# A call of GELU and of the exponential on one element, ahead of the first real one of each round

## What was changed

A tile of one element for each of two functions, a semaphore for each, and a helper on ScalarE that applies the function to one element of a constant tile. It is called once a round ahead of the round's first GELU (in the program, behind the transposes' copies for A1) and once ahead of the first exponential of layer 0 (behind three copies that seed the scores). From the second round on, a call waits for the end of the same call of the round before. Nothing else reads the results.

```diff
         gate = sb("gate", [1, 1])
+        spark = {"Exp": sb("spark_exp", [1, 1]), "Gelu": sb("spark_gelu", [1, 1])}
...
+        s_spark = {n: sem("s_spark_" + n) for n in ("Exp", "Gelu")}
...
+            def table_ahead(x, n):
+
+                if not x.known or x.i > 0:
+                    act.wait_ge(s_spark[n], x.count(1, 0))
+                act.activation(spark[n][:, :], ones[0:1, 0:1], {"Exp": ACT.Exp, "Gelu": ACT.Gelu}[n]).then_inc(s_spark[n], 1)
+
...
                 turned(s4, "A1")
+                table_ahead(Strip(i, 0), "Gelu")
                 gelu(s6, 1, 0)
                 turned(s1, "A0")
                 turned(s3, "M0")
...
                 seed(s4, 1, 1)
                 seed(s4, 1, 2)
+                table_ahead(Strip(i, 0), "Exp")
                 exps(s2, 0, 0)
                 v_out(s4, 1)
```

## The program it belongs to

```python
def block(x, L):                      # both layers, cut to what matters
    h = windows(roll(ln(x), (-3, -3)))
    q, k, v = split(h @ qkv_w + qkv_b)
    attn = softmax(q * scale @ k.T + rel_bias + shift_mask)
    x = x + roll(unwindow(attn @ v @ proj_w + proj_b), (3, 3))
    m = gelu(ln(x) @ fc1_w + fc1_b)
    if L == 0:
        m = ln(m)
    return x + m @ fc2_w + fc2_b
```

## Where the time went without the edit

| | |
|---|---|
| time, median of 3 runs (lowest to highest) | 6766.94 us (6766.27 to 6767.63) |
| profiled execution: its time, its span | 6768.22 us, 6766.4 us |
| mean granted TensorE clock | 0.993 |
| TensorE (PE) busy | 6490.4 us, 96% |
| ScalarE (ACT) busy | 5582.5 us, 83% |
| VectorE (DVE) busy | 5373.0 us, 79% |
| GpSimd (POOL) busy | 4507.8 us, 67% |
| chain that ended last, by engine | PE 95%, ACT 3%, issue 1%, DVE 1% |

### Its profile

One profiled execution on the slowest core, in us unless ns is written; L12 is line 12 of the kernel. 1 busy time (PEld: TensorE's weight loads), 2 busy tenths in 40 slices (PEclk: granted clock), 3 DMA queues, 4 the chain that ended last, 5 costly groups with the idle time before them and its releaser, 6 DMA issues.

```text
span 6766.4 us, 288144 instructions
## 1 busy us (share of the span) xinstructions
PE 6490.4 (96%) x97836; PEld 5930.6 (88%) x97836; DVE 5373.0 (79%) x19245; ACT 5582.5 (83%) x11780; POOL 4507.8 (67%) x4612
## 2 busy tenths in 40 slices
PE   6999999999999999999999999999999999999999
PEld 5988888888888888888888888888888888888888
DVE  5878787878888888888888888888888888888786
ACT  4888888888888888888888888888888888888887
POOL 3666666666666666666666666666666666666665
PEclk8999999999999999999999999999999999999998
DMA  2111111111111111111111111111111111111111
GB/s 62 52 48 48 49 48 49 48 49 47 49 47 49 47 49 48 49 48 49 48 49 48 49 48 49 48 50 47 50 47 50 47 49 47 49 48 48 48 48 36
DMA packets 604535, 327.88 MB, mean 48 GB/s; under 512 B 449917, under 2 KB 603903, under 8 KB 604095
## 3 DMA queue, kind: packets, MB, share of 16 engines
q1 hardware_dynamic: 603992, 322.32, 18.2%
q10 hardware_dynamic: 486, 4.82, 0.2%
HBM read 82.89 MB, written 38.54 MB: 18 GB/s over the span
## 4 chain that ended last, share of the span: by engine, by line
PE 95%; ACT 3%; issue 1%; DVE 1%; SPq 0%; DMA 0%; POOL 0%; ACTq 0%; DVEq 0%; POOLq 0%
PE ps L402 21%; PE ps L553 16%; PE ps L499 12%; PE ps L466 9%; PE ps L417 9%; PE ps L420 7%; PE ps L418 7%; PE ps L445 6%; PE ps L523 6%; ACT hid L705 2%; PE ps L560 2%; SPq L294 0%; ACTq L635 0%; DMA wproj<-in_wproj 0%; PE ps L396 0%
## 5 line engine op out<-in xcount | busy, mean ns | idle before, releaser
L975 POOL TENSOR_TENSOR rstdA<-var_epsA,minus_half 98x4 f32<-98x4 f32 x512 | 519.1, 1014 | 1646.4 <-DVE var_epsA L843 1646.3
L874 DVE TENSOR_TENSOR shifted<-ps,negmax 113x392 f32<-113x392 f32 x2048 | 1160.9, 567 | 213.0 <-DVE negmax L870 0.5
L870 DVE TENSOR_REDUCE negmax<-ps 113x8 f32<-113x392 f32 x2048 | 1143.5, 558 | 200.3 <-PE ps L466 200.3
L688 ACT ACTIVATE probsT<-ps 98x392 f32<-98x392 f32 x2048 | 959.2, 494 | 341.7 <-PE ps L402 341.1
L681 ACT ACTIVATE probs<-shifted 113x392 f32<-113x392 f32 x2048 | 1048.8, 524 | 124.1 <-DVE shifted L874 120.5
L402 PE MATMUL ps<-ident,probs 113*98 113x113 f32 x8192 | 1075.4, 264 | 9.1 <-ACT probs L681 6.2
L673 ACT ACTIVATE ps<-table 113x392 f32 (+1 forms) x2048 | 937.5, 493 | 8.7 <-DVE x_mid L897 2.6
L499 PEld LDWEIGHTS ps<-vM,probsT 98*49 98x49 f32 x32768 | 816.3, 125 | 137.3 <-issue 73.7
L499 PE MATMUL ps<-vM,probsT 98*49 98x18 f32 (+1 forms) x32768 | 899.5, 202 | 0.1
L402 PEld LDWEIGHTS ps<-ident,probs 113*98 113x98 f32 x8192 | 824.3, 129 | 48.0 <-ACT probs L681 12.1
L705 ACT ACTIVATE hid<-ps,bfc 128x392 f32<-128x392 f32 x1536 | 793.9, 600 | 12.0 <-PE ps L420 8.8
(11 more groups left out here) (104 smaller groups left out, 15405.9 us busy)
## 6 DMA issues: line engine op xcount, KB each, us to landing
kM<-kT SPq DMA_DIRECT2D x512, 85.8 KB
vM<-vA SPq DMA_DIRECT2D x1024, 41.3 KB
vM<-vA SPq DMA_DIRECT2D x1024, 38.3 KB
x_in<-in_x SPq DMA_DIRECT2D x256, 147.0 KB
x_again<-in_x SPq DMA_DIRECT2D x256, 147.0 KB
kM<-kT SPq DMA_DIRECT2D x1024, 36.8 KB
x_keep<-x_next SPq DMA_DIRECT2D x256, 147.0 KB
out_y<-y_out SPq DMA_DIRECT2D x256, 147.0 KB
```

Source lines behind the costliest of these rows:

```text
L688: act.activation(probsT[:, unit_buffer(L, u), :, :, :], free(ps[bank_of[f"T{L}{u}"]][0:PT, 0:1], (SP, 4), (64, 2), (1, TOK)), ACT.Copy).th ...
L870: dve.tensor_reduce(negmax[:, buf, :], s, AX.X, ALU.max, negate=True).then_inc(s_mx[L], 1)
L874: dve.tensor_tensor(shifted[0:SP, buf, :].rearrange("p (h k) -> p h k", k=TOK), s, free(negmax[:, buf, 0:1], (1, 8), (0, TOK)), ALU.add).t ...
L975: pool.tensor_tensor(rstd[n][:, :], var_eps[n][:, :], minus_half[:, :], ALU.pow).then_inc(s_rstd[n], 1)
```

## Timing with the edit

Change in run time: -3.8%.

The kernel takes 6509.93 us (median of 4 runs, 6508.03 to 6511.41) against 6767.28 us before (median of 4 runs as well): 257 us less, a ratio of 0.962 with a 95% interval of 0.960 to 0.964. The profiled execution took 6510.31 us, its span is 6508.5 us, and the granted clock is 0.993 as before.

The account below looks back on a forecast made before the run. TensorE bounds the kernel where the change acts, held up once a round by ScalarE. Removing that wait at 0.97 us a round over 246 rounds gives 239 us, the exponential's call nothing: 6528 us, between 6490 and 6575.

Parts of the forecast that it names:

- The load of 1.28 us: Table load of the round's first GELU on ScalarE: moves into 1.52 us of idle time, leaving 0.24 us for the call.
- TensorE's wait at the key projection: Layer 1, PSUM bank the round's first GELU must empty: wait vanishes, worth 1.03 us a round by starts, 246 rounds.
- VectorE's copies behind the GELU: Copies after the round's first GELU: may give a little back, so 0.97 us a round was taken.
- The exponential's call: One-element call behind layer 0's score seeds: moves nothing, lies well off TensorE's path, worth nothing.

## Looking back

### Why the prediction was right

The main cause of the 257 us: ScalarE's table load for the first GELU of a round stood behind the wait for the fc1 product, so this GELU, and the copies that ScalarE makes behind it, came about 1.3 us late. They held TensorE at two places of each round: at the key projection, whose PSUM bank the GELU empties, and at the third fc1 chunk, whose bank VectorE empties after those copies. The one-element call lets the load run in the idle time ahead of that wait. It is shown from three sides. The GELU's call alone took 6490 us, against 6767 us before. The same call with its load held behind the wait took 6800 us. And no call at all, only the GELU's two waits exchanged so that the load no longer stands behind the product, took 6508 us. The call is one way to move the load; no other merit of it showed.

Point by point:

- The load of 1.28 us was to fit into the idle 1.52 us, with the call. It does. The call takes 0.20 us; from the start of the load to the start of the GELU it is 1.53 us, and the GELU now starts about 0.1 us after the fc1 product, where it was 1.4 us. The Trainium skill (ScalarE: Activation LUTs, What ACT_TABLE_LOAD costs) states about 1283 ns for the load, and the trace has 1283 ns; it adds about 1380 ns of drain to every switch, and here a load begins 0.02 us behind the last copy and the next activation 0.01 to 0.02 us behind the load, so the measurement decides.
- TensorE's wait at the key projection was to vanish and to be worth 1.03 us a round by starts, not the 0.81 us that its idle time shows. It vanished, and this pair of products came 1.037 us closer. The idle time leaves out the 0.22 us by which the transposes (0.50 us long) and the projection (0.28 us behind their start) overlap when nothing holds them.
- That this became 257 us of the kernel's time was in part luck. The prediction knew only the wait at the key projection. Taking away that wait alone, by another bank for the key projection and no load moved, left the time at 6767 us: TensorE then waited 237.5 us at the third fc1 chunk. The prediction's sum came out because the same late load fed both waits, which it didn't say.
- VectorE's copies behind the GELU were to give a little back, 1.03 down to 0.97 us. This term was mis-sized, in sign too. VectorE had itself been waiting for ScalarE's copies behind the GELU (263.1 us in 249 rounds before, 12.9 us in 3 after), and as those came earlier, the third fc1 chunk gained 0.084 us more. In all eight kernels the chunk starts 0.146 to 0.148 us after VectorE has emptied its bank, so VectorE set its start already before, and still does.
- The exponential's call was to be worth nothing. By itself it is, 6769 us against 6767 us with that call alone. But the full change is 20 us slower than the GELU's call alone. The seeds of layer 0's scores (the copies that fill their PSUM banks) begin 0.08 us later in each round, and TensorE's scores with them. That is no work of the call, since a kernel with both calls and one more wait has the short round, 24.833 us. What delays the seeds in this one program is open.
- The sum: 1.037 + 0.084 - 0.086 (the later seeds) is 1.035 us of the 1.054 us by which a round became shorter; 257 us over 246 rounds are 1.046 us each. The forecast was 0.97 us, 239 us in all, so 6528 us, and 6510 us lie well inside 6490 to 6575. The 0.084 us gained, where 0.06 us of loss were allowed for, and the 0.086 us lost at the seeds, which no term foresaw, cancelled: that too was luck.

### What to carry to other kernels

Where a function's table is loaded behind an idle time, ask which wait stands ahead of the load. In these kernels the load stands directly ahead of its activation, behind every wait that the activation doesn't carry itself, so the order of two waits, or a call of one element ahead of them, took the load off TensorE's path, 1.05 to 1.13 us a round. Before taking away a wait that the profile shows, look for the next one behind the same cause: a change of bank removed 201 us of shown waiting here and gained nothing, and moving the load removed both ways at once. A wait that lies under products still drawn as running isn't in the list of waits; a start that follows another engine's end by the same time in every round and every kernel (0.146 to 0.148 us here) gives it away. Measure a wait of TensorE by starts of products, against the same pair unhindered, not by its idle time, and take that as its worth only if no other wait takes its place.

### What the runs showed of the hardware that was not expected

A semaphore wait that an activation carries itself doesn't hold the table load ahead of it: with the call made to wait for the fc1 product, the load still started 0.02 us behind the copies, and the call behind it waited 0.16 us for the product.

One program, the full change, started the seeds 0.078 us later in every round than the other seven kernels (0.61 us behind the exponential ahead of them, against 0.53 us), with the same instructions around them. It cost most of the 20 us; its cause wasn't tested.
